# A threshold search on VectorE, written out, with the next candidates formed while TensorE counts

**Profiler page.** The page is one execution under the profiler, slowest core; times in us unless marked ns, Lnnn a source line. Parts: engine busy times, 40 slices in busy tenths (PEclk is TensorE's granted clock), DMA queues, the critical chain, the costliest instruction groups (busy, mean ns, idle before and its releaser), DMA issues.

```text
span 797.8 us, 15931 instructions
## 1 busy us (share of the span) xinstructions
PE 580.9 (73%) x3745; PEld 429.4 (54%) x3747; DVE 503.5 (63%) x1815; ACT 402.9 (51%) x1476; POOL 383.8 (48%) x556
## 2 busy tenths in 40 slices
PE   4999999999999997021999749999997301033992
PEld 2677777777777765010999714455554200013872
DVE  3675566666666654501788549999999477402871
ACT  1677777667777774100676525677775300001550
POOL 1463444433443444275355446777776100474774
PEclk9999999999999999555999959999999555555996
DMA  9823100000000000012122140000000000011330
GB/s 330 295 83 85 33 2 0 0 0 0 0 0 0 0 2 1 14 54 61 52 68 67 36 105 0 2 2 0 0 0 0 0 0 1 24 54 54 100 100 17
DMA packets 37102, 32.79 MB, mean 41 GB/s; under 512 B 5784, under 2 KB 34203, under 8 KB 36800
## 3 DMA queue, kind: packets, MB, share of 16 engines
q1 hardware_dynamic: 32512, 23.73, 10.0%
q0 software_dynamic: 4544, 8.54, 3.2%
HBM read 18.45 MB, written 14.71 MB: 42 GB/s over the span
## 4 chain that ended last, share of the span: by engine, by line
DVE 21%; PE 15%; issue 10%; POOL 8%; DMA 2%; DVEq 1%; ACT 1%; POOLq 0%; SPq 0%; ACTq 0%
POOL sorted L400 7%; PE bank L623 6%; PE bank L631 5%; DVE num L1238 5%; DVE geT L1320 2%; DVE arena L1225 2%; DVE yl L1259 1%; PE bank L616 1%; DVE ph L1212 1%; DVE lden L1250 1%; DVE rdn L1254 1%; DVE fn L973 1%; DVEq L1188 1%; DVE arena L1232 1%; DVE xt L1266 1%
## 5 line engine op out<-in xcount | busy, mean ns | idle before, releaser
L378 POOL TENSOR_TENSOR pr<-pr,rden 128x256 f32<-128x256 f32 x64 | 39.4, 616 | 161.8 <-DVE rden L1023 160.8
L400 POOL DMA_INDIRECT sorted<-xt,slots x64 | 61.7, 965 | 97.4 <-DVE slots L1153 78.5
L866 ACT ACTIVATE fnT<-bank 128x128 f32<-128x128 f32 x78 | 22.2, 284 | 170.7 <-PE bank L616 170.4
L1014 DVE CUSTOM_DVE_ANT_0 sneg<-bank,cf 128x128 f32<-128x128 f32 (+1 forms) x256 | 76.2, 354 | 45.8 <-PE bank L496 45.6
L973 DVE TENSOR_SCALAR fn<-xr 128x128 f32<-128x128 f32 x78 | 28.3, 363 | 86.1 <-DMA xr<-sorted 85.6
L791 ACT ACTIVATE pr<-sneg,mneg 128x128 f32<-128x128 f32 x128 | 50.4, 394 | 60.0 <-DVE mneg L1014 60.0
L422 POOL TENSOR_TENSOR arena<-ph,lv 128x1024 f32<-128x1024 f32 x32 | 62.4, 1950 | 28.6 <-DVE ph L1212 28.6
L473 PE MATMUL bank<-nT,wqkv_sb 128*128 128x256 f32 x256 | 71.9, 405 | 0.8 <-ACT nT L826 0.8
L623 PE MATMUL bank<-fnT,arena 128*128 128x128 f32 x468 | 69.4, 287 | 0.0
L687 PE MATMUL bank<-arena,cf 128*128 128x512 f32 x128 | 68.0, 615 | 1.7 <-POOL arena L422 1.6
L631 PE MATMUL bank<-arena,hT 128*128 128x128 f32 x468 | 67.3, 281 | 0.4 <-ACT hT L874 0.3
(11 more groups left out here) (190 smaller groups left out, 1400.8 us busy)
## 6 DMA issues: line engine op xcount, KB each, us to landing
sorted<-pad SPq DMA_DIRECT2D x78, 66.0 KB, 1.7
xr<-sorted SPq DMA_DIRECT2D x78, 66.0 KB, 1.8
w_sb<-in_w SPq DMA_DIRECT2D x1, 4624.0 KB, 14.3
xt<-in_x SPq DMA_DIRECT2D x4, 512.0 KB, 8.9
w_sb<-in_w SPq DMA_DIRECT2D x1, 2048.0 KB, 17.9
xt<-x_mid SPq DMA_DIRECT2D x4, 512.0 KB, 6.0
sorted<-xt,slots POOLq DMA_INDIRECT x64, 2.3
wqkv_sb<-in_wqkv SPq DMA_DIRECT2D x1, 768.0 KB, 6.6
```

What stands on the lines that cost most here:

```text
L400: pool.indirect_dma_start(dst, bass.IndirectOffsetOnAxis(ap=slots[:, t:t + 1].bitcast(u32), axis=0), xt[:, t, :], None).then_inc(rs("scatt ...
L1014: ins = dve.tensor_tensor_reduce(sneg[:, h % 4, tb:2 * tb + 1, :].rearrange("p n s -> p (n s)"), Sb[h % 2][:, tb * P:(2 * tb + 1) * P], ma ...
```

**Timings so far.**

- median of 3 runs: 800.59 us (800.33 to 801.11)
- the profiled execution: 799.59 us, span 797.8 us
- busy in the span: TensorE 580.9 us, VectorE 503.5, ScalarE 402.9, GpSimd 383.8
- mean granted clock of TensorE: 0.868 of full speed

**Reference program.**

```python
logits = xt @ Wg
probs = jax.nn.softmax(logits, axis=-1)
pT = probs.T                               # 8 experts x 4096 tokens
_, top_idx = jax.lax.top_k(pT, cap)        # cap = 4096 // 8 = 512
sel = jnp.zeros((E, T), dtype=bool).at[jnp.arange(E)[:, None], top_idx].set(True)
masked = jnp.where(sel, pT, -jnp.inf)
assigned = sel.any(axis=0)
tok2exp = jnp.where(assigned, jnp.argmax(masked, axis=0), jnp.argmax(pT, axis=0))
...
for e in range(E):
    gate = jnp.where(tok2exp == e, weights, 0.0)
    h = jax.nn.gelu(xt @ W1[e], approximate=False) @ W2[e]
    out = out + gate[:, None] * h
```

**Patch.** Both loops over the rounds are written out. A round no longer forms its candidates from the threshold. Instead, after its counts are issued, VectorE forms `follow`: for each of the four possible outcomes (last axis) the four candidates of the next round (middle axis). When the sums arrive, the mask is taken over 4 x 4 elements and the maximum over the outcomes leaves the next candidates in `cand`. The last round copies instead of forming candidates. The output that the squares of linear attention throw away moves to the buffer of the first attention's scores.

```diff
-        thr = sb("thr", [P, 1], i32)
         cand = sb("cand", [P, 4], i32)
         counts = sb("counts", [P, 4], bf16)
-        passed = sb("passed", [P, 4])
+        passed = sb("passed", [P, 4, 4])
+        follow = sb("follow", [P, 4, 4], i32)
...
-        unused = sb("unused", [P, 5, D])
+        unused = sneg[:, :, :, :].rearrange("p h n s -> p (h n) s")
...
-            with pe.Fori(0, ROUNDS // 3) as m:
-                for j in range(3):
-                    wait(pe, rs("ge_ready", 1), 3 * m + j + 1)
-                    pe.matmul(Cb[:, 0:4], same_b, counts[:, :], start=True, stop=True).then_inc(rs("cnt_ps", 1), 1)
+            for n in range(ROUNDS):
+                wait(pe, rs("ge_ready", 1), n + 1)
+                pe.matmul(Cb[:, 0:4], same_b, counts[:, :], start=True, stop=True).then_inc(rs("cnt_ps", 1), 1)
...
-            link(dve.memset(thr[:, :], 0))
-
-            def search_round(n, done):
-
-                def step(ins, j):
-                    ins.then_inc(search, 1)
-                    dve.wait_ge(search, done + j)
-                step(dve.tensor_tensor(cand[:, :], bits_sb[:, bass.ds(n, 1), :].rearrange("p o j -> p (o j)"),
-                                       bc(thr[:, 0:1], [P, 4]), ALU.bitwise_or), 1)
+            link(dve.tensor_copy(cand[:, :], bits_sb[:, 0, :]))
+
+
+            def search_round(n):
+
                 for j in range(3):
                     ins = dve.tensor_scalar(geT[:, j, :], lgT[:, :], cand[:, j:j + 1].bitcast(fp32), None, ALU.is_ge,
                                             ALU.add, accum_out=counts[:, j:j + 1])
                 ins.then_inc(rs("ge_ready", 1), 1)
+                if n + 1 < ROUNDS:
+                    link(dve.tensor_tensor(follow[:, :, :], bc(bits_sb[:, n + 1, :, None], [P, 4, 4]),
+                                           bc(cand[:, None, :], [P, 4, 4]), ALU.bitwise_or))
+                else:
+                    link(dve.tensor_copy(follow[:, :, :], bc(cand[:, None, :], [P, 4, 4])))
                 dve.wait_ge(rs("cnt_ps", 1), n + 1)
-                step(dve.scalar_tensor_tensor(out=passed[:, :], in0=Cb[:, 0:4], scalar=float(CAP),
-                                              in1=cand[:, :].bitcast(fp32), op0=ALU.is_ge, op1=ALU.mult), 2)
-                step(dve.tensor_reduce(thr[:, :].bitcast(fp32), passed[:, :], AX.X, ALU.max), 3)
-            with dve.Fori(0, ROUNDS // 3) as m:
-                for j in range(3):
-                    search_round(3 * m + j, 9 * m + 3 * j)
+                link(dve.scalar_tensor_tensor(out=passed[:, :, :], in0=bc(Cb[:, None, 0:4], [P, 4, 4]), scalar=float(CAP),
+                                              in1=follow[:, :, :].bitcast(fp32), op0=ALU.is_ge, op1=ALU.mult))
+                link(dve.tensor_reduce(cand[:, :].bitcast(fp32), passed[:, :, :], AX.X, ALU.max))
+            for n in range(ROUNDS):
+                search_round(n)
+            thr = cand[:, 3:4]
```

**Estimate beforehand.** The prediction took the second routing's threshold search, one VectorE chain, to bound the span: 6.3 us less from rounds and turns and about 0.25 at the start, together 6.6, giving 794.0 us, range 792.3 to 796.0.

**Outcome.** Change in run time: -0.81%.

The changed kernel takes 794.13 us (median, 792.75 to 795.15) against 800.46 us for the kernel before: a ratio of 0.9919, 95% interval 0.9902 to 0.9936. That is 6.3 us less, with an interval from 5.1 to 7.8. Each median is of four runs here; the 800.59 us given above is the median of three of the same four.

The account below looks back on a forecast made before the run.

Parts of the forecast that it names:

- All of it lies on the path: Second routing's threshold search: whatever it loses comes off the span, and everything behind it moves earlier unchanged.
- TensorE's clock to rise at another place in the work: Granted clock, half from the search until the experts run: its rise can move a microsecond or two against the work, either way.
- No turns of the loop: Threshold search: the turns of the loop and the way out, 2.2 us of 36.3 us, go away.
- A round of 2.0 us: Threshold search: a round falls from 2.27 us to 2.0, 15 last 30.0 us; with no turns, 6.3 us less.
- The forming fits into TensorE's time: Each search round: the new OR of 16 elements ends about 663.34, before the mask at 663.43, fitting by a tenth.
- The start: Start of the threshold search: it loses its first OR, about 0.25 us less.
- The discarded output in another buffer costs nothing: Linear attention's squares: their discarded output lands in a buffer the first attention has long left, at no cost.
- The way to end slower: Written-out code stalls on instruction fetch by 0.5 us a round, clock rises 3 us late: about 804 us; chance of slower 0.01.

**Why the prediction was right, and which of its terms was not.**

**The main cause.** The second routing's threshold search is one chain on VectorE in which nothing else runs, and it became 5.46 us shorter: 30.83 us from first count to first flag, where it was 36.29. Both parts of the change pay, and writing the loop out pays more. With the rounds written out and the candidates formed as before the search took 32.14 us (the kernel 795.45 us, beside 800.08 for the kernel before). With the loop kept and the candidates formed early it took 33.25 us (the kernel 796.58). So writing out is worth 4.15 us alone and 2.42 us on top of the early forming; early forming is worth 3.04 us alone and 1.31 us on top of writing out. The parts don't add up, since the loop's register operations lay between the steps of a round before, 0.11 us (0.30 from maximum to OR, 0.19 in straight code), and each part takes them off the path by itself (15 times 0.11 is about 1.7 us, and 4.15 + 3.04 less 5.46 is 1.73): in the looped kernel with early forming they run during the counts, and a round has the same 2.05 us as in straight code. In straight code early forming saves 0.19 us a round (from maximum to count 0.39, then 0.20) and gives 0.08 back, 0.07 from matmul to mask and 0.01 for the larger mask.

**All of it lies on the path: right.** From the first flag to the end it is 129.18 us before and 129.13 us after. The forecast had allowed for TensorE's clock to rise at another place in the work, and it did. It stands at half (1.2 GHz) when the experts begin, and rises to full (2.4 GHz) while they run: in the kernel before the granted clock is 0.50 from 731.25 to 737.20 us and 1.00 from 737.21 on. Ahead of the experts TensorE was busy for 6.0 of 42 us (687 to 729). Three matmul groups of the kernel before, and two of the kernel after, by the timeline:

```profile
731.25 0.48 PE L616 MATMUL bank<-cf,fn 128*128 128x128 f32 x1 [17.17 <-DVE fn L973]
...
736.14 1.06 PE L631 MATMUL bank<-arena,hT 128*128 128x128 f32 x4
...
737.21 0.63 PE L623 MATMUL bank<-fnT,arena 128*128 128x128 f32 x4
```
```profile
724.49 0.47 PE L616 MATMUL bank<-cf,fn 128*128 128x128 f32 x1 [17.80 <-DVE fn L972]
...
729.36 0.61 PE L631 MATMUL bank<-arena,hT 128*128 128x128 f32 x4
```

Four matmuls that take 1.06 us at half clock take 0.61 to 0.63 at full. That speed is reached 5.96 us after the experts' first matmul before, and 4.87 us after it in the changed kernel. At the end of the program almost no gain from this is left: from the experts' first matmul to the end it is 66.55 us before and 66.41 after.

**No turns of the loop: right.** A turn cost 0.50 us over a plain round (2.77 against 2.27), and the first one about 0.3 us more. The kernel that kept the loop still paid 0.49 us a turn. The Trainium skill, page "Advanced Engine Details and Errata", section "Control Flow Timing", puts a compare-and-branch at about 108 ns. The trace of the kernel before doesn't agree; its records of this instruction are 50 to 56 ns long, and the measurement decides:

```profile
L1327 DVEq COMPARE_BRANCH  x5: 50/56/56, 639.3 to 668.5; - x5
```

Either is a small part of the 0.50 us of a turn. At one turn the maximum starts at 646.23, register operations follow at 646.4, the branch at 646.6, register operations again at 646.9, and the OR at 647.04. Most of the turn is the time around the branch's record, which no run here takes apart.

**A round of 2.0 us: too low by 0.05, and this is the term that was mis-sized.** The sum had 1.35 us for counts and handover, 0.22 from matmul to mask and 0.20 for each step after it, with 15 ns more for each of the two larger operations. Measured are 1.35, then 0.29, 0.21 and 0.20. Only matmul to mask is off: 0.29 us, not 0.22. From maximum to count it is 0.20 us as forecast, but the 0.50 us that it was before had been put down to the forming alone, and 0.11 of that was the loop's: written out and with the candidates formed as before, it is 0.39. The forming fits into TensorE's time as forecast. It ends 0.27 us before the mask, where 0.09 had been expected, since it starts 1.20 us after the first count and not 1.30, and since the mask comes later. But its wait isn't free in the order in which it was written, first for the forming and then for the sums. With the forming ahead of the counts, and so only one wait at the mask, the mask started 0.22 us after the matmul. With both waits kept and the wait for the sums written first, it also started after 0.22 us, in all 15 rounds of the one execution, and the search took 29.80 us, close to the 30.0 of the forecast. So the order of the waits costs 0.07 us in each of 15 rounds, 1.03 us in all, and of the 6.3 us forecast for the search 5.46 came.

Of the mechanism the Trainium skill, page "Perfetto Trace Analysis", section "Identifying Dependency Chains", says that an instruction that waits on several engines may get semaphore instructions of its own ahead of it. The trace agrees: in each of the 15 rounds of the changed kernel VectorE's sequencer runs one such instruction of 21 ns, at the line of the wait that is written second, and the kernel with one wait at the mask runs none. In the changed kernel it is the wait for the sums. In the round whose matmul starts at 642.57 it is recorded at 642.8, and only then, at 642.86, does the mask start. With the order swapped the separate instruction is the wait for the forming. In the round whose matmul starts at 641.35 it is recorded at 641.4, while TensorE still works, and the mask starts at 641.57. So the wait that ends last costs 0.07 us when it is an instruction of its own, and nothing more when it is left to the mask.

**The start: too small.** One step less was priced at 0.25 us. From the copy of the turned probabilities to the first count it went from 1.03 to 0.67 us, 0.36 less: in the kernel that is written out but forms its candidates as before it was 0.79, so 0.24 of the 0.36 came from leaving the loop's entry out, and 0.12 from the step that went.

**The discarded output in another buffer costs nothing: right by the traces, though not tried alone.** From the first indirect store of the first routing to the copy ahead of the search it is 298.9 us before (631.3 less 332.4) and 298.7 after (630.3 less 331.6). In the four kernels built to take the change apart, which have the buffer moved too, it is 298.6 to 299.4.

**Why the total still agreed.** Search and start give 5.8 us in the trace against 6.6 forecast; the medians differ by 6.3, within an interval from 5.1 to 7.8. What remains is no larger than what runs differ by ahead of the search: among the changed kernel and those four, whose instructions are the same up to there, the copy ahead of the search started between 630.06 and 632.46 us, on both sides of the 631.30 of the kernel before. So the forecast of 794.0 us beside 794.13 measured owes a part of their closeness to that scatter.

**The way to end slower did not come.** It supposed that the longer straight code would stall by 0.5 us a round and that TensorE's clock would rise 3 us late; it rose 1.1 us earlier in the experts' work. Neither size had been taken from a measurement. Every round from the first to the last has the same 2.05 to 2.06 us. The Trainium skill, page "Runtime: NRT & Kernel Launch", section "Instruction fetch mechanics", says that the sequencer fetches the next block of code while it runs the present one, and that a taken branch breaks this when its target lies outside the blocks of code held; by that rule straight code is the safe side. The trace agrees, as far as 15 equal rounds show it.

**What to carry to other kernels.**

In a chain of operations of 0.16 us each, a loop costs at its turns (0.5 us) and also between the steps (0.11 us here), so price both, and check which of them an overlap would hide anyway before adding two gains. Work put into another engine's time still adds a wait to the next step. Where one of two waits is long met and the other comes last, try the order: here the wait that ends last had to be written first, so that the other one became the separate instruction, and that was worth 0.07 us a time.

**What the runs showed of the hardware that was not expected.**

Two waits of one VectorE instruction aren't symmetric. With the wait for VectorE's own operation written first and the wait for TensorE second, the mask started 0.29 us after the matmul's start; with the two swapped, or with the wait for TensorE alone, 0.22 us. The wait that was written second ran as an instruction of its own, 21 ns long, in VectorE's sequencer. Register operations of a loop cost 0.11 us on the path between two dependent steps, and nothing in a round in which they ran during the counts. A compare-and-branch of VectorE was recorded at 50 to 56 ns, in a turn that cost 0.50 us.
